# Two-layer graph convolution in fp32r: the first aggregation's products in two halves of 64 contraction rows

## The edit

Each matmul of 128 contraction rows in the first aggregation becomes two of 64 rows: rows 0 to 63 go to the tile's bank, rows 64 to 127 to the bank two further on, one after the other in turn. `product`, which the other stages keep, is the old form. VectorE adds both banks to `res`. The next stage begins at bank 4 instead of 2, its first use of banks 0 to 3 waits for the last two tiles, and the last tile is taken before the third unit's symmetric sum instead of after it.

```diff
-        HT, FIRST, SUM, JUNK = 2, 2, 4, (4, 5, 6, 7)
+        HT, FIRST, SUM, JUNK = 2, 4, 4, (4, 5, 6, 7)
+        LOWER, K2 = 2, P // 2
...
-            return (G + 7 * q + FORMS.index(name)) % 8
+            return (FIRST + 2 + 7 * q + FORMS.index(name)) % 8
...
+            def row_halves(bank, w, a, first, last):
+
+                for wi, ai in ((0, 0), (0, 1), (1, 0)):
+                    for h in range(2):
+                        r = slice(K2 * h, K2 * (h + 1))
+                        ins = nc.tensor.matmul(acc[:, bank + LOWER * h, :], w[wi][r, :], a[ai][r, :],
+                                               start=first and (wi, ai) == (0, 0), stop=last and (wi, ai) == (1, 0))
+                return ins
...
-                    ins = product(acc[:, bank, :], (blk_hi[:, par, m], blk_lo[:, par, m]), act_tile(k),
-                                  k == 0, k == NT - 1)
+                    stationary = blk_hi[:, par, m], blk_lo[:, par, m]
+                    if halves:
+                        ins = row_halves(bank, stationary, act_tile(k), k == 0, k == NT - 1)
+                    else:
+                        ins = product(acc[:, bank, :], stationary, act_tile(k), k == 0, k == NT - 1)
...
-            aggregate(1, 0, 0, fresh=0, head=True)
-            aggregate(2, 1, 1)
+            aggregate(1, 0, 0, fresh=0, head=True, halves=True)
+            aggregate(2, 1, 1, halves=True)
...
-                aggregate(t + 1, par, par)
+                aggregate(t + 1, par, par, halves=True)
...
-            aggregate(NT, 1, 1, release=True)
+            aggregate(NT, 1, 1, release=True, halves=True)
...
-                if (FIRST + i) % 8 == 0:
+                if (FIRST + i) % 8 in (0, LOWER):
                     pe.wait_ge(s_x1, NT - 1)
-                if (FIRST + i) % 8 == 1:
+                if (FIRST + i) % 8 in (1, 1 + LOWER):
                     pe.wait_ge(s_x1, NT)
...
-                nc.vector.tensor_tensor(res[:, t, :], acc[:, par, :], res[:, t, :], ALU.add).then_inc(s_x1, 1)
+                chained(nc.vector.tensor_tensor(res[:, t, :], acc[:, par, :], res[:, t, :], ALU.add), n + 1)
+                nc.vector.tensor_tensor(res[:, t, :], acc[:, par + LOWER, :], res[:, t, :], ALU.add).then_inc(s_x1, 1)
                 dve.wait_ge(s_x1, t + 1)
-                tile_stats(t, n)
+                tile_stats(t, n + 1)
...
-            TILE = 2
+            TILE = 3
...
-            symmetric(0, 2, 1, 2)
             take_x1(NT - 1, 1, n)
             n += TILE
+            symmetric(0, 2, 1, 2)
```

More of the change, by code:

```diff
@@ L469, in act_tile, with aggregate @@
                 return act_hi[:, k, :], act_lo[:, k, :]
-            def aggregate(split, bank, par, fresh=None, release=False, head=False):
+            def row_halves(bank, w, a, first, last):
[5 more added lines that the diff above has]
+                return ins
+            def aggregate(split, bank, par, fresh=None, release=False, head=False, halves=False):
                 if head:
```

## The computation

```python
h = jnp.maximum(_layernorm(x, axis=-1), 0.0)                # x: 2048 x 512
x = x + (jnp.matmul(adj, jnp.matmul(h, weight)) + bias)     # adj: 2048 x 2048
h = jnp.maximum(_layernorm(x, axis=-1), 0.0)
S = (adj + adj.T) * 0.5
a = S + jnp.eye(2048)
deg = jnp.sum(a, axis=1)
dinv = jnp.where(deg > 0, deg ** (-0.5), 0.0)
x = x + adj @ ((dinv[:, None] * a * dinv[None, :]) @ h)
```

## Where the time went without the edit

| | |
|---|---|
| Median of 3 runs | 578.68 us (578.29 to 579.45) |
| The profiled execution | 578.03 us, its span 576.2 us |
| TensorE matmul busy | 568.8 us (99%) |
| VectorE busy | 390.1 us (68%) |
| ScalarE busy | 285.4 us (50%) |
| Granted TensorE clock | full (1.00) |

### One profiled run, no edit

The page is one execution under the profiler, slowest core; times in us unless marked ns, Lnnn a source line. Parts: engine busy times, 40 slices in busy tenths (PEclk is TensorE's granted clock), DMA queues, the critical chain, the costliest instruction groups (busy, mean ns, idle before and its releaser), DMA issues. The chain is left out here.

```text
span 576.2 us, 9553 instructions
## 1 busy us (share of the span) xinstructions
PE 568.8 (99%) x3092; PEld 494.7 (86%) x3092; DVE 390.1 (68%) x507; ACT 285.4 (50%) x861; POOL 53.9 (9%) x58
## 2 busy tenths in 40 slices
PE   8999999999999999999999999999999899999997
PEld 6887888888888888888888888888889899999997
DVE  6888647565565546975644435539599998779772
ACT  4577797677677673433232422135826333333330
POOL 0333411113113111000000000000000000000000
PEclk9999999999999999999999999999999999999999
DMA  7997989756757557799966766622225444442411
GB/s 231 243 204 150 245 248 292 201 163 217 198 164 219 145 180 185 191 231 242 221 200 175 208 188 196 192 73 73 74 91 165 125 150 130 147 146 79 144 38 36
DMA packets 79679, 97.94 MB, mean 170 GB/s; under 512 B 6176, under 2 KB 55328, under 8 KB 77344
## 3 DMA queue, kind: packets, MB, share of 16 engines
q1 hardware_dynamic: 77056, 92.95, 57.8%
q0 software_dynamic: 2304, 4.20, 4.3%
q10 hardware_dynamic: 288, 0.39, 0.2%
HBM read 76.55 MB, written 20.97 MB: 169 GB/s over the span
## 5 line engine op out<-in xcount | busy, mean ns | idle before, releaser
L407 PE MATMUL acc<-act_hi,blk_hi 128*128 128x512 f32 (+2 forms) x768 | 275.2, 358 | 0.5 <-DVE blk_lo L906 0.5
L409 PE MATMUL acc<-act_hi,blk_lo 128*128 128x512 f32 (+2 forms) x768 | 275.0, 358 | 0.0
L408 PE MATMUL acc<-act_lo,blk_hi 128*128 128x512 f32 (+2 forms) x768 | 275.0, 358 | 0.0
L906 DVE TENSOR_TENSOR blk_lo<-tr,blk_hi 128x1024 fp32r<-128x1024 f32 (+2 forms) x79 | 114.3, 1448 | 79.4 <-ACT blk_hi L726 60.3
L407 PEld LDWEIGHTS acc<-act_hi,blk_hi 128*128 128x128 f32 x768 | 145.1, 189 | 21.7 <-issue 0.7
L409 PEld LDWEIGHTS acc<-act_hi,blk_lo 128*128 128x128 f32 x768 | 145.1, 189 | 21.4
L408 PEld LDWEIGHTS acc<-act_lo,blk_hi 128*128 128x128 f32 x768 | 145.1, 189 | 21.2
L643 ACT ACTIVATE blk_hi<-tr 128x128 fp32r<-128x128 f32 x256 | 75.3, 296 | 39.2 <-issue 18.7
L726 ACT CAST blk_hi<-tr 128x1024 fp32r<-128x1024 f32 x32 | 33.7, 1052 | 111.6 <-PE acc L409 101.8
L817 ACT CAST blk_hi<-tr 128x1024 fp32r<-128x1024 f32 x29 | 30.3, 1051 | 46.3 <-PE acc L409 37.3
L643 ACT ACTIVATION_READ_ACCUMULATOR blk_hi<-tr 128x1 f32 x256 | 48.0, 187 | 0.0
(11 more groups left out here) (115 smaller groups left out, 584.1 us busy)
## 6 DMA issues: line engine op xcount, KB each, us to landing
tr<-adj_t_blocks SPq DMA_DIRECT2D x50, 512.0 KB, 4.5
nat<-in_adj_dram SPq DMA_DIRECT2D x64, 256.0 KB, 5.8
adj_t_blocks<-tr SPq DMA_DIRECT2D x16, 1024.0 KB, 3.9
nat<-in_adj_dram SPq DMA_DIRECT2D x128, 128.0 KB, 3.0
late<-adj_t_blocks SPq DMA_DIRECT2D x10, 512.0 KB, 5.1
res<-in_L_gnn_bias_dram POOLq DMA_DIRECT2D x16, 256.0 KB, 10.2
out_dram<-res SPq DMA_DIRECT2D x62, 64.0 KB, 3.0
res<-in_x_dram SPq DMA_DIRECT2D x8, 256.0 KB, 7.4
```

Of the source, the lines that this page charges most:

```text
L407: nc.tensor.matmul(dst, w[0], a[0], start=first, stop=False)
L408: nc.tensor.matmul(dst, w[0], a[1], start=False, stop=False)
L409: return nc.tensor.matmul(dst, w[1], a[0], start=False, stop=last)
L906: nc.vector.tensor_tensor(lo, raw, hi.bitcast(fp32), ALU.subtract).then_inc(s_blo, 1)
```

## Measured

New time over old: 1.0017, so close to no change.

The changed kernel takes 579.33 us (median of 20 runs) and the one before 578.40 us in the same 20 rounds. The ratio is 1.0017, with a 95% interval of 1.0010 to 1.0024: 0.93 us slower, about 0.6 to 1.4 us. The profiled execution has a span of 577.6 us.

A forecast was written before the change was run, and what follows sets the result against it. The prediction took TensorE, back to back at full clock, to bound the first aggregation. Its sum was 578.7 - 10.2 + 0.7 = 569.2 us; it predicted 569.5 us, between 566 and 583 us.

The forecast's parts named there:

- 10.2 us gained by matmuls of 64 rows in two row groups: First aggregation: a pair of half matmuls takes 213.3 ns instead of 226.7, which over 768 pairs saves 10.2 us.
- its gamble: First aggregation: neighbouring matmuls in different row groups run side by side, which no row of the earlier trace showed.
- The rival that the prediction named: First aggregation: row groups do not overlap, 768 more matmuls add 164 us, about 742 us; chance of slower 0.38.
- a group's switch hides behind the other group's columns: First aggregation: one row group's 13.3 ns switch is covered by the other's stream, so a pair takes 213.3 ns.
- 13.3 ns per matmul: TensorE: the part of each 226.7 ns matmul taken as a switch independent of columns; 512 columns stream in 213.3 ns.
- the lesser case: First aggregation: groups run side by side but each pays its own switch, time near 579 us; chance of the same 0.19.
- The second add of 0.69 us: VectorE, each tile, before a transposition and blk_lo: claimed to fit, as VectorE waits 0.74 us for ScalarE.
- The 0.7 us set down for the last tile: VectorE at the last tile: only there may the second add cost time, some 0.7 us.

The follow-up runs named there:

- run 163: Not a run label but a duration, 163 us of matmuls: kernel before, first aggregation cut to rows 0 to 63; four executions took 579.00 to 590.61 us.

## Looking back

### Why the prediction was wrong

The prediction was 569.5 us (its sum gives 569.2), with 10.2 us gained by matmuls of 64 rows in two row groups, and the kernel came out 0.93 us slower than before, at 579.33 us.

**The main cause.** Two matmuls of 64 rows in different row groups run side by side, and the pair takes exactly the time of the one matmul of 128 rows that it replaces: 24 of either take 5.44 us, 226.7 ns each. So TensorE's pace in the first aggregation is unchanged at 10.88 us per tile. What the change adds is four transitions of TensorE between matmuls of 128 and of 64 rows. They cost 0.78 us together in the profiled execution (0.63 us behind the kernel before where the aggregation begins, 1.41 us behind at the last matmul), and the difference of the medians is 0.93 us (0.6 to 1.4). With transitions in every block (256 in place of 4) the kernel took 634.19 us, 0.218 us for each one more.

**Right: the two halves run side by side.** The prediction called this its gamble, since no row of the trace before showed it. With only the upper 64 rows of each block in the sum, half the work, the matmuls still started 226.7 ns apart; the second half comes at no cost beside it. The rival that the prediction named, halves that don't overlap and 742 us, was far off. The Trainium skill says in "TensorE: Matmul & The Clock Gate", "Why this matters for your kernels", that a single matmul with few contraction rows takes the time of a full one and that the gain is in tiles that run at once. This case agrees that a half alone takes the time of a full one (226.7 ns) and that two halves run at once (226.7 ns for the pair); but that pair only replaces one full matmul of 226.7 ns, so here it gains nothing.

**Wrong: a group's switch hides behind the other group's columns.** This is the step that failed, and it was the whole gain. The prediction read 13.3 ns per matmul that do not depend on its columns (226.7 ns at 512 columns, 120 at 256) and let the other group's columns cover them. But each group has to take in all its 512 columns for each matmul, and if the 13.3 ns belong to the group, no neighbour can give them back. The run that shifted the lower group by 0.11 us against the upper one tells it: each went on to its next matmul while the other was in the middle of its columns, and pairs still took 226.7 ns; at 579.86 us its ratio to the kernel before, 1.0017, was that of the plain change. If a switch stopped the whole array, the shifted run would have shown 240 ns. The prediction had this outcome in a sentence, "nothing is gained and the time stays near 579 us", as the lesser case; it is the one that came.

**Missing: the transitions.** The sum had no term for going from one form to the other. The trace before couldn't price it, having only matmuls of 128 rows; the trace after shows it at 59.39 to 60.04 us, where two starts take 0.65 us in place of 0.45. The Trainium skill says in "TensorEngine Tiling (Array Packing)", "Key Properties", that changing the tiling mode drains TensorE. The trace agrees that the change costs time, 0.22 us each; whether draining is what costs it, no run here shows.

**Right about VectorE, wrong about the last tile.** The second add of 0.69 us went into the 0.74 us that VectorE had waited for ScalarE, and tiles stayed 10.88 us apart. The 0.7 us set down for the last tile did not come: from the last matmul of the aggregation to the very last one of the kernel, the changed kernel falls only from 1.15 to 1.41 us behind the one before. These 0.26 us are about the price of the one transition there and leave no room for a wait of 0.7 us for the last adds.

**What stays open.** What the 13.3 ns are was not taken apart; the runs show only that they come with each matmul of a row group and that the other group's work does not cover them. Between the two profiled spans lie 1.4 us, of which 0.63 us are there before the first changed matmul (the last matmul in front of the aggregation starts at 58.76 us before and 59.39 after). They arise in a part that the change does not touch: over the six profiled executions of all the kernels here this matmul starts anywhere from 58.74 to 59.72 us. So they are not counted as a cost of the change.

### What to carry to other kernels

Splitting a full contraction over row groups gained nothing here, since each group must still take in all columns and pays its own fixed part per matmul: count the columns and the fixed parts for each group, not for the array. Side by side, the second half came free beside the first (226.7 ns for one half and for two), so a gain is to be looked for where rows stand idle; no run here tried that. A run with half the rows left out prices it before anything is rebuilt. Change between row forms as seldom as possible, since each change here cost about as much as a whole matmul of 512 columns (0.22 against 0.227 us).

### What the runs showed of the hardware that was not expected

TensorE does not start matmuls strictly in the order of the program across row groups. With three matmuls of the upper group issued ahead of three of the lower one, the fourth started with the first (59.99 us), and the kernel took 579.80 us (one execution) in place of the 637 that starts in order would have cost by estimate. The Trainium skill's "TensorE: Matmul & The Clock Gate", "The mechanism" under its part on packing, says that matmuls start and end in program order, without reordering; this run differs, and the measurement decides.

With half of the rows left out, the granted clock fell from 1.00 to 0.50 (2.4 to 1.2 GHz) at about 224 us in the profiled execution; its mean is 0.98, as in two of the three others, and 1.00 in the fourth, so the same program does not always do this. TensorE had run 163 us of matmuls of 64 rows back to back, and then the eight narrow ones of 16 columns. Matmuls started 0.43 us apart until after 240 us, and such executions took 10 to 12 us longer (589.04 to 590.61 against 579.00 us). With both halves running the profile shows a full clock (1.00) there. What exactly brought it down was not taken apart.
